# GpSimd normalises the attention probabilities, the output projection runs in three fp32r terms, the last unit runs by single graphs, and the order of work is new

## The chip, the cores and the metric

The kernel runs on all 8 cores of one Trainium2 chip. Every core does the same program on its own 16 of the 128 graphs; nothing is exchanged. The metric is the device time of the slowest core in microseconds (us).

The engines are named as in the profile: PE is TensorE's matmul and PEld its weight load, DVE is VectorE, ACT is ScalarE, POOL is GpSimd, SP issues the DMAs.

## The reference, cut to what matters

The input x is 128 graphs of 128 nodes with 256 features, all over one adjacency matrix. Four layers follow one another, each as x = layernorm(x + layer(x)). Attention has 8 heads of 32 features.

```python
# layer A: attention over neighbours, projection, an inner layernorm
q, k, v = split(x @ w_qkv)
attn = softmax(where(mask == 0, -inf, (q @ k.T) * hd ** -0.5))
o = (attn @ v) @ w_proj + b_proj
A = o + layernorm(o) * gamma + beta
# layer B: attention with biases
attn = softmax((x@Wq + bq) @ (x@Wk + bk).T / sqrt(hd) + (1 - adj) * -1e9)
B = (attn @ (x@Wv + bv)) @ Wo + bo
# layer C: graph convolution
C = norm_adj @ (x @ weight) + bias
# layer D: a max over relu of neighbour sums, which comes down to
# relu of a product with adj.T, shifted by its row maximum and b
```

## The kernel before, in words

Two graphs are a pair; a core has 8 pairs (0 to 7). A unit is one attention layer of one pair. The 16 units run as A0 A1 A2 B0 A3 B1 A4 B2 A5 B3 A6 B4 A7 B5 B6 B7; they are numbered 0 to 15, so unit 12 is A7 and 13 to 15 are B5 to B7. The convolution (C) and the pooling (D) of a pair follow its B unit in later steps.

Each engine has a function `step(u)`, a list of calls in an order written out by hand, and runs it for u = -3, -2, ... . A call is skipped where the unit that it names doesn't exist or is of the other kind. Engines meet only at semaphores; each runs its own list in order.

What one unit does, with the lines of the profile:
- `transpose_input` (L332): PE transposes x; `input_hi` (ACT, L599) and `input_lo` (DVE, L780) split it into a rounded fp32r part and the rest.
- `project` (L349, q and k) and `project_v` (L362): three fp32r terms, hi times lo, hi times hi, lo times hi, 12 matmuls of 256 columns each.
- `score_mask` (L373) writes the mask into four PSUM banks, one for each group g of heads, once `exps` of the unit before is done with them; `score` (L385) adds q k in four calls.
- `row_max` (DVE, L787), `exps` (ACT, L633, for graph b and group g, two heads in a call), which also sums the denominators.
- `probs_transpose` (L395, n = 0 to 3, each 4 transposes for one graph and half of the heads), `save_probs` (ACT, L640).
- `invert` (DVE, L793), `widen` (DVE, L800) and `scales_transpose` (PE, L405) bring 1/denominator, repeated over a head's 32 features, into the transposed layout; `save_scales` (ACT, L644) copies it out of PSUM.
- `values` (L417) multiplies transposed probabilities, not yet normalised, with v. `scale_heads` (DVE, L808) multiplies the result with the scales into oT.
- `output` (L441): oT times the projection weights, in plain fp32: 4 matmuls, which the trace shows as 8 instructions.
- An A unit goes on with `project_done`, `statistics("I")`, `norm_inside` (L875 and L882), `statistics("A")` and `normalise_a`; a B unit with `add_resid`, `statistics("B")`, `normalise_b`, `mix` (L481), `convolve` (L429), the same again for C, then `pool_product` (L500), `save_pooled`, `pool_terms`, `pool_rectify`, `pool_sum` (POOL, L1024), `statistics("D")`, `normalise_d` and a store. `normalise` is L843.
- POOL adds the residuals (L994), and computes each reciprocal root by `inverse_root` (L1029).

All small PSUM tiles go through a ring of four banks in the order in which PE takes them; PE waits for the bank of four uses ago to be emptied. The weights are loaded and split into hi and lo by ACT and DVE in the first steps, seven blocks in all. The last unit is handled like every other, two graphs at a time, and the steps simply run on to empty the pipeline.

Of the kernel before, what the change touches and what calls it, by code (L numbers as in the profile page):

```python
# [22 lines left out]
F32 = mybir.dt.float32  # L23
# [35 lines left out]
def gnn_kernel(nc, a, out, batches):  # L59
# [8 lines left out]
    def graphs(u, part):  # L68
        return range(NB)
# [10 lines left out]
    with ExitStack() as ctx:  # L80
# [18 lines left out]
        w_hi = {s: sb(f"w_hi_{s}", [P, FC, 3 * D], F32R) for s in "AB"}  # L99
        w_lo = {s: sb(f"w_lo_{s}", [P, FC, 3 * D], F32R) for s in "AB"}  # L100
# [37 lines left out]
        inv_wide = [sb(f"inv_wide{s}", [P, NB, HEADS, HD]) for s in SETS]  # L138
        scale_T = [sb(f"scale_T{s}", [P, FC, NB, P]) for s in SETS]
        pT = [sb(f"pT{s}", [P, NB, FC, GROUPS * P]) for s in SETS]  # L140
        oT = [sb(f"oT{s}", [P, FC, NB, P]) for s in SETS]
# [27 lines left out]
        weights_loaded = {name: sem(f"weights_loaded_{name}") for name in ("q_A", "kv_A", "out_A", "B", "out_B", "conv")}  # L169
# [15 lines left out]
        inv_ready = sem("inv_ready")  # L185
        scales_ready = sem("scales_ready")
# [59 lines left out]
        def some_graphs(t, u, part):  # L246

            return flat4(t)

        def mixed(u, part):  # L250
            of = bank("mix", u, part)[:]
            return of

        def head_scales(u, b, c):

            return inv_wide[u % 2][:, b, c * GROUPS:(c + 1) * GROUPS].rearrange("p h d -> p (h d)")
# [15 lines left out]
        def blk(n):  # L272
# [8 lines left out]
            (chunked(name), stage["B"][:, :, blk(n)], w_hi["B"][:, :, blk(n)], w_lo["B"][:, :, blk(n)], "B", 3)  # L281
            for n, name in enumerate(("L1_gnn_Wq", "L1_gnn_Wk", "L1_gnn_Wv"))
        ] + [(chunked("L2_gnn_weight"), stage["conv"][:], conv_hi[:], conv_lo[:], "conv", 1)]
        BLOCKS_A, BLOCKS_B = 3, 6

        steps = range(-3, last_unit + 9)
# [3 lines left out]
        def _(pe):  # L290
# [107 lines left out]
            def scales_transpose(u):  # L398

                pe.wait_ge(scales_ready, u + 1)  # L400
                to, done = take_bank("scale", u)
                for c in range(FC):
                    for b in range(NB):
                        at = (c * NB + b) * P
                        last = tr(to[:, at:at + P], head_scales(u, b, c), ident[:])  # L405
                last.then_inc(done, 1)
# [26 lines left out]
            def output(u, part=0):  # L433
                layer = units[u][0]
                if u in first_unit.values():
                    pe.wait_ge(weights_loaded[f"out_{layer}"], 16)
                pe.wait_ge(*emptied("o", u, part))
                to, done = take_bank("proj", u, part)
                for b in graphs(u, part):
                    for c in range(FC):  # L440
                        last = mm(to[:, b * D:(b + 1) * D], oT[u % 2][:, c, b, :], stage[layer][:, c, 3 * D:],  # L441
                                  start=(c == 0), stop=(c == FC - 1))
                last.then_inc(done, 1)
# [17 lines left out]
            def fold_bias():  # L461

                pe.wait_ge(*emptied("columns", 0))
                pe.wait_ge(weights_loaded["out_B"], 16)
# [38 lines left out]
            def step(u):  # L503
                if is_unit(u, "A"): score(u, 3)
                if is_unit(u - 1, "B"): probs_transpose(u - 1, 3)
                if is_unit(u - 1, "B"): scales_transpose(u - 1)
                if is_unit(u - 1, "B"): values(u - 1)
                if is_unit(u - 3, "B"): convolve(u - 3)
                if is_unit(u - 1, "A"): scales_transpose(u - 1)
                if is_unit(u - 1, "A"): values(u - 1)  # L510
                if is_unit(u - 4, "B"): pool_product(u - 4)
                if is_unit(u, "A"): project_v(u)
                if is_unit(u + 1, "B"): transpose_input(u + 1)
                if is_unit(u + 1, "A"): project(u + 1, 0, "q")
                if is_unit(u - 2, "B"): mix(u - 2)
                if is_unit(u - 1, "B"): output(u - 1)
                if is_unit(u - 1, "A"): output(u - 1)
                if is_unit(u, "B"): project_v(u)
                if is_unit(u + 1, "B"): project(u + 1, 0, "q")
                if u == 0: transpose_graph()  # L520
                if is_unit(u + 1, "B"): project(u + 1, 1, "k")
                if u == 0: fold_bias()
                if is_unit(u + 1, "A"): project(u + 1, 1, "k")
                if is_unit(u, "A"): probs_transpose(u, 0)
                if is_unit(u + 2, "A"): transpose_input(u + 2)
                if is_unit(u + 1, "A"): score_mask(u + 1)
                if is_unit(u + 1, "B"): score_mask(u + 1)
                if is_unit(u, "A"): probs_transpose(u, 2)
                if is_unit(u, "B"): probs_transpose(u, 0)
                if u == -1: spread_columns()  # L530
# [541 lines left out]
```

## Time and profile before

| what | us |
|---|---|
| median of 3 runs | 266.96 |
| lowest and highest run | 266.76, 269.0 |
| the profiled execution, its own time | 266.13 |
| its span on the slowest core (core 0) | 264.3 |
| spans of the other cores | 261.1 to 263.8 |
| PE, DVE, ACT, POOL busy | 241.5, 195.1, 193.5, 71.7 |

The span runs from the first to the last instruction of the slowest core; 1.8 us lie around it. Matmuls are pipelined, so a busy PE is not PE at its peak, and the end of a matmul is modelled. A group's mean is the duration of one instruction; instructions of one engine can overlap by a fraction, so in a row of the chain a run of them takes less than their sum.

### The profile page before, as it was taken

The page shows a single profiled execution, that of the slowest core. Times are in us where ns is not written, and L with a number is a line of the kernel's source. Part 1 is how long each engine was busy: PE and PEld are TensorE (multiplying, and loading weights), DVE is VectorE, ACT ScalarE, POOL GpSimd, SP SyncE. Part 2 cuts the span into 40 slices and gives each one's busy share as a digit, 9 for nine tenths or more (in the row PEclk, how much of TensorE's full clock was granted, in tenths as well). Part 3 has the DMA queues.
Part 4 walks back from the last instruction along what each step waited for, and adds up shares of the span by engine and source line. Part 5 has one row for each costly group of instructions (what it writes and reads, how often), then busy time and mean ns, then how long its engine had stood idle before and what let it go on. Part 6 is the DMA issues. An engine that isn't in the chain of part 4 may idle for free.

```text
span 264.3 us, 6485 instructions; the slowest of 8 cores (261.1 to 264.3 us)
## 1 busy us (share of the span) xinstructions
PE 241.5 (91%) x2362; PEld 201.6 (76%) x2377; DVE 195.1 (74%) x498; ACT 193.5 (73%) x717; POOL 71.7 (27%) x81
## 2 busy tenths in 40 slices
PE   6899999999999999999999999999999999995420
PEld 2878897978888889697978798888979897883200
DVE  0533369899848785779786978878897897789972
ACT  3238898989697968896888779786979897951230
POOL 1021004241205121502351234313341206144532
PEclk9976999999999999999999999999999999999965
DMA  5903001001001000100001000100010001001012
GB/s 152 278 21 81 0 2 43 0 2 41 2 0 42 0 4 4 40 2 0 2 0 43 4 1 0 42 2 0 4 43 0 2 0 42 1 2 41 0 40 79
DMA packets 6999, 7.04 MB, mean 27 GB/s; under 512 B 428, under 2 KB 6968, under 8 KB 6968
## 3 DMA queue, kind: packets, MB, share of 16 engines
q1 hardware_dynamic: 6968, 6.63, 8.5%
q8 instruction: 19, 0.31, 0.5%
q14 instruction: 12, 0.10, 0.1%
HBM read 4.53 MB, written 2.10 MB: 25 GB/s over the span
## 4 chain that ended last, share of the span: by engine, by line
PE 74%; ACT 12%; DVE 7%; issue 3%; DMA 2%; POOL 1%; POOLq 0%; DVEq 0%; SPq 0%; ACTq 0%
PE ring L349 15%; PE ring L395 11%; PE ring L362 9%; PE scores L385 9%; PE ring L441 7%; ACT probs L633 7%; PE ring L417 6%; PE scores L373 4%; PE ring L429 4%; PE ring L405 3%; PE ring L332 2%; DMA stage_A<-in_L_gnn_w_qkv 2%; PE ring L481 2%; PE ring L500 2%; POOL z_D L1024 1%
## 5 line engine op out<-in xcount | busy, mean ns | idle before, releaser
L633 ACT ACTIVATE probs<-scores,neg_max 128x128 f32<-128x128 f32 x256 | 90.9, 391 | 4.4 <-DVE neg_max L787 4.1
L633 ACT ACTIVATION_READ_ACCUMULATOR probs<-scores,neg_max 128x1 f32 x256 | 58.8, 230 | 0.0
L640 ACT COPY pT<-ring 128x512 f32<-128x512 f32 x64 | 37.4, 618 | 16.8 <-PE ring L395 16.8
L787 DVE TENSOR_REDUCE neg_max<-scores 128x4 f32<-128x512 f32 x64 | 41.8, 682 | 6.5 <-PE scores L385 6.3
L395 PE MATMUL ring<-ident,probs 128*128 128x128 f32 x256 | 39.2, 280 | 0.7 <-ACT kT L618 0.4
L395 PEld LDWEIGHTS ring<-ident,probs 128*128 128x128 f32 x256 | 28.5, 140 | 8.3 <-ACT kT L618 1.5
L385 PE MATMUL scores<-kT,qT 32*128 32x128 f32 x512 | 25.8, 306 | 0.3 <-ACT kT L618 0.3
L385 PEld LDWEIGHTS scores<-kT,qT 32*128 32x128 f32 x512 | 18.6, 189 | 6.4 <-issue 6.3
L780 DVE TENSOR_TENSOR xT_lo<-ring,xT_hi 128x512 fp32r<-128x512 f32 x16 | 11.1, 691 | 12.4 <-ACT xT_hi L599 12.4
L1029 POOL TENSOR_TENSOR rstd_I<-var_eps_I,minus_half 128x2 f32<-128x2 f32 x8 | 6.8, 847 | 47.1 <-DVE var_eps_I L834 47.0
L808 DVE TENSOR_TENSOR oT<-ring,scale_T 128x512 f32<-128x512 f32 x16 | 11.1, 692 | 9.8 <-ACT scale_T L644 7.8
L417 PE MATMUL ring<-pT,v 128*32 128x128 f32 x512 | 17.5, 276 | 0.0
L349 PE MATMUL ring<-xT_hi,w_lo_A 128*128 128x256 f32 x64 | 15.9, 333 | 1.6 <-DVE w_lo_A L775 1.6
L994 POOL TENSOR_TENSOR resid_A<-x_in_A,spread_B 128x512 f32<-128x512 f32 x8 | 10.1, 1271 | 26.1 <-DVE pre_sum L867 18.9
L1024 POOL TENSOR_TENSOR z_D<-pool_relu,x_in_D 128x512 f32<-128x512 f32 x8 | 10.4, 1302 | 21.4 <-ACT pool_relu L673 21.4
L441 PE MATMUL ring<-stage_B,oT 128*128 128x256 f32 x64 | 15.4, 384 | 0.0
L500 PE MATMUL ring<-x_in_D,adj_T 128*128 128x512 f32 x16 | 9.8, 696 | 6.1 <-DVE x_in_D L843 6.1
L417 PEld LDWEIGHTS ring<-pT,v 128*32 128x32 f32 x512 | 12.9, 109 | 2.9 <-issue 2.5
L441 PE MATMUL ring<-stage_A,oT 128*128 128x256 f32 x64 | 15.1, 379 | 0.0
L349 PEld LDWEIGHTS ring<-xT_hi,w_lo_A 128*128 128x128 f32 x64 | 11.4, 214 | 4.2 <-issue 2.2
L624 ACT COPY v<-ring 128x512 f32<-128x512 f32 x16 | 9.6, 597 | 6.3 <-PE ring L362 6.3
L349 PE MATMUL ring<-xT_lo,w_hi_A 128*128 128x256 f32 x64 | 14.0, 303 | 0.1
(139 smaller groups left out, 579.9 us busy)
## 6 DMA issues: line engine op xcount, KB each, us to landing
x_in_A<-in_x SPq DMA_DIRECT2D x8, 256.0 KB, 2.8
out<-result SPq DMA_DIRECT2D x8, 256.0 KB, 2.1
stage_A<-in_L_gnn_w_qkv SPq DMA_DIRECT2D x3, 256.0 KB, 4.7
stage_A<-in_L_gnn_w_proj SPq DMA_DIRECT2D x1, 256.0 KB, 6.7
stage_B<-in_L_gnn_Wq SPq DMA_DIRECT2D x1, 256.0 KB, 3.9
stage_B<-in_L_gnn_Wk SPq DMA_DIRECT2D x1, 256.0 KB, 4.4
stage_B<-in_L_gnn_Wv SPq DMA_DIRECT2D x1, 256.0 KB, 4.8
stage_B<-in_L_gnn_Wo SPq DMA_DIRECT2D x1, 256.0 KB, 5.3
```

The lines of the kernel that those rows point to most:

```text
L349: last = mm(to[:, oc * NB * P:(oc + 1) * NB * P], w[:, c, cols], x[:, c, :], start=(n == 0), stop=(n == len(terms) - 1))
L362: last = mm(to[:, b * D:(b + 1) * D], x[:, c, b * P:(b + 1) * P], w[:, c, 2 * D:3 * D], start=(n == 0), stop=(n == len(terms) - 1))
L385: last = mm(scores[g][:, at:at + P], qT[u % 2][rows, c, b, :], kT[u % 2][rows, c, b, :], start=False, stop=end)
L395: last = tr(to[:, g * P:(g + 1) * P], probs[u % 2][:, b, c * GROUPS + g, :], ident[:])
L417: last = mm(to[g * HD:(g + 1) * HD, at:at + P], v[u % 2][:, b, h * HD:(h + 1) * HD], pT[u % 2][:, b, c, g * P:(g + 1) * P], start=True, st ...
L441: last = mm(to[:, b * D:(b + 1) * D], oT[u % 2][:, c, b, :], stage[layer][:, c, 3 * D:], start=(c == 0), stop=(c == FC - 1))
L500: mm(to[:, cols], adj_T[:], flat(x_in("D", p))[:, cols], start=True, stop=True).then_inc(done, 1)
L633: last = nc.scalar.activation(probs[s][:, b, h, :], scores[g][:, slot * P:(slot + 1) * P], ACT.Exp, bias=neg_max[s][:, g, slot:slot + 1], ...
L640: nc.scalar.copy(pT[u % 2][:, n // FC, n % FC, :], bank(f"pT{n}", u)[:]).then_inc(emptied_sem(f"pT{n}", u), 1)
L780: tt(xT_lo[s][:].rearrange("p c t -> p (c t)"), bank("xT", u)[:], xT_hi[s][:].rearrange("p c t -> p (c t)").bitcast(F32), ALU.subtract).th ...
L787: nc.vector.tensor_reduce(neg_max[u % 2][:, g, :], scores[g][:].rearrange("p (n k) -> p n k", k=P), AX_X, ALU.max, negate=True).then_inc(m ...
L1024: tt(z_D[p % 2][:, of], pool_relu[:, of], x_in("D", p)[:, of], ALU.add).then_inc(z_ready["D"], 1)
```

## The change

1. `widen`, `scales_transpose`, `save_scales` and `scale_heads` are gone. `invert` runs for each graph alone, and a new `scale_probs` on POOL multiplies the probabilities in place by 1/denominator, in four calls a unit, each over 128 partitions by 4 heads by 128 columns. `probs_transpose` waits for it instead of for `exps`.
2. The values' result is split into hi and lo (`heads_hi` on ACT, `heads_lo` on DVE), and `output` runs in three fp32r terms by `by_features`, as the convolution did. For that the two projection weights are split as well: nine blocks instead of seven.
3. The last unit (15) runs from `values` on by single graphs (parts 0 and 1).
4. Every engine's list has another order. The lists run as steps up to unit 13's; what remains is written out call by call for each engine.

The core of the diff, with the order of one step where the text speaks of it:

```diff
     def graphs(u, part):
-        return range(NB)
+        return range(part, part + 1) if u == last_unit else range(NB)
...
+        def heads_and_scale(u, b, c):
+            heads = slice(c * GROUPS, (c + 1) * GROUPS)
+            by = inv_denom[u % 2][:, b, heads].rearrange("p (h o) -> p h o", o=1).to_broadcast([P, GROUPS, P])
+            return probs[u % 2][:, b, heads], by
...
-        steps = range(-3, last_unit + 9)
+        steps = range(-3, last_unit - 1)
...
             def probs_transpose(u, n):
                 b, c = divmod(n, FC)
                 to, done = take_bank(f"pT{n}", u)
+                pe.wait_ge(probs_ready[n], u + 1)
                 for g in range(GROUPS):
-                    pe.wait_ge(exp_done[g], NB * u + b + 1)
...
             def output(u, part=0):
                 layer = units[u][0]
-                pe.wait_ge(*emptied("o", u, part))
-                to, done = take_bank("proj", u, part)
-                for b in graphs(u, part):
-                    for c in range(FC):
-                        last = mm(to[:, b * D:(b + 1) * D], oT[u % 2][:, c, b, :], stage[layer][:, c, 3 * D:],
-                                  start=(c == 0), stop=(c == FC - 1))
-                last.then_inc(done, 1)
+                first_use(u, BLOCKS_A if layer == "A" else BLOCKS_B)
+                pe.wait_ge(oT_hi_ready, u + 1 + part)
+                by_features("proj", u, part, oT_hi[u % 2], oT_lo[u % 2], w_hi[layer][:, :, 3 * D:], w_lo[layer][:, :, 3 * D:],
+                            emptied("o", u, part))
...
-            def save_scales(u):
+            def heads_hi(u, part=0):
+                act.wait_ge(*filled("o", u, part))
+                nc.scalar.copy(some_graphs(oT_hi[u % 2], u, part), of_graphs("o", u, part)).then_inc(oT_hi_ready, 1)
...
-            def invert(u):
+            def invert(u, b):
                 for g in range(GROUPS):
-                    dve.wait_ge(exp_done[g], NB * (u + 1))
+                    dve.wait_ge(exp_done[g], NB * u + b + 1)
...
+            def heads_lo(u, part=0):
+                dve.wait_ge(oT_hi_ready, u + 1 + part)
+                tt(some_graphs(oT_lo[u % 2], u, part), of_graphs("o", u, part), some_graphs(oT_hi[u % 2], u, part).bitcast(F32),
+                   ALU.subtract).then_inc(emptied_sem("o", u, part), 1)
...
+            def scale_probs(u, b, c):
+                pool.wait_ge(inv_ready[b], u + 1)
+                probs_, by = heads_and_scale(u, b, c)
+                tt(probs_, probs_, by, ALU.mult).then_inc(probs_ready[b * FC + c], 1)
```

The new lists, for a step of a B unit (its A unit is the one before it) and for the following step of an A unit, in the order in which the calls run in the full stage:

```
PE    B step: project q (B), output (B before), project_v (B), project k (B), probs_transpose A 0, score_mask,
              score 0 1 2, pool_product, score 3, probs_transpose A 1 3 2, transpose_input (next A), values A,
              mix (B before), project q (next A), output A, project k (next A)
      A step: project_v (A), probs_transpose B 1, score_mask, score 0 1 2 3, convolve, probs_transpose B 0 3 2,
              transpose_input (next B), values B
ACT   B step: exps A (0,3) (0,1) (1,2), save_q B, exps A (1,1) (1,0) (1,3), save_k B, save_v B, save_probs A 0,
              save_pooled, save_probs A 1 3 2, input_hi, exps B (0,0), heads_hi A, exps B (0,1), mix_hi, exps B (0,2) (0,3)
      A step: exps B (1,1) (1,0) (1,3), save_q A, exps B (1,2), save_k A, save_v A, pool_rectify, save_probs B 1,
              exps A (0,0), save_probs B 0 3 2, input_hi, exps A (0,2), heads_hi B
DVE   B step: invert A 0, statistics B, normalise_c, invert A 1, statistics D, normalise_b, row_max B 0 1 3 2,
              input_lo, heads_lo A, normalise_d, mix_lo
      A step: pool_terms, invert B 0, project_done A, statistics I, norm_inside, invert B 1, statistics A,
              row_max A 0 2, add_resid C, row_max A 3, normalise_a, input_lo, row_max A 1, heads_lo B, statistics C, add_resid B
POOL  B step: scale_probs A (0,0) (0,1), inverse_root B, pool_sum, scale_probs A (1,1) (1,0), inverse_root D,
              residual_b, residual_c
      A step: scale_probs B (0,1) (0,0), inverse_root I, scale_probs B (1,0) (1,1), inverse_root A, residual_a,
              inverse_root C
```

In the first steps `project_v(0)` stands ahead of the scores of unit 0, and the columns and rows of the biases are spread after those scores (before: ahead of them). In the written-out end, PE has the scores of units 14 and 15 before any transposes of unit 14's probabilities; on POOL `pool_sum(last_unit - 4)` stands between the first two and the last two `scale_probs` of unit 15, and its `pool_rectify` stands on ACT behind unit 14's four `save_probs`. SP's loads keep their order.

## Rows read from the trace of the kernel before

**Rows 1.** The page, busy time by engine: us, share of the span, instructions.

```profile
PE 241.5 (91%) x2362; PEld 201.6 (76%) x2377; DVE 195.1 (74%) x498; ACT 193.5 (73%) x717; POOL 71.7 (27%) x81
```

**Rows 2.** Windows: length, then PE, PEld, DVE, ACT, POOL busy, PE clock, DMA.

```profile
65.10:91.20 26.10, 25.99 (x278) 22.22 (x280) 18.92 (x46) 21.88 (x87) 6.09 (x7) 1.00 0.04 11
91.20:204.60 113.40, 112.25 (x1168) 95.73 (x1176) 91.12 (x233) 93.09 (x352) 33.69 (x35) 1.00 0.04 11
...
230.20:264.30 34.10, 16.37 (x114) 11.02 (x112) 25.46 (x75) 9.67 (x21) 14.09 (x15) 0.83 0.09 31
```

**Rows 3.** The chain in order of time: start us, us, engine, tile, line, instructions.

```profile
13.91 0.86 PE scores L373 x4
...
147.96 0.81 PE scores L373 x3
...
176.34 0.81 PE scores L373 x3
...
180.28 0.58 PE ring L395 x4
180.87 0.44 PE ring L405 x4
...
186.40 4.27 ACT probs L633 x24
...
193.85 0.88 PE scores L385 x24
...
196.33 1.06 PE ring L500 x2
...
198.71 1.73 PE ring L441 x8
200.44 1.39 PE ring L362 x12
```

**Rows 4.** Groups by line, DVE and ACT: busy us, mean ns, idle before.

```profile
L808 DVE TENSOR_TENSOR oT<-ring,scale_T 128x512 f32<-128x512 f32 x16 | 11.1, 692 | 9.8 <-ACT scale_T L644 7.8 <-PE ring L417 2.0
L800 DVE COPY inv_wide<-inv_denom 128x512 f32<-128x512 f32 x16 | 6.8, 425 | 0.4
L793 DVE RECIPROCAL inv_denom<-denom 128x16 f32<-128x16 f32 x16 | 4.0, 252 | 8.3 <-ACT probs L633 8.3
L644 ACT COPY scale_T<-ring 128x512 f32<-128x512 f32 x16 | 9.7, 604 | 3.3 <-PE ring L405 3.3
```

**Rows 5.** Groups by line, POOL.

```profile
L1024 POOL TENSOR_TENSOR z_D<-pool_relu,x_in_D 128x512 f32<-128x512 f32 x8 | 10.4, 1302 | 21.4 <-ACT pool_relu L673 21.4
L1029 POOL TENSOR_TENSOR rstd_I<-var_eps_I,minus_half 128x2 f32<-128x2 f32 x8 | 6.8, 847 | 47.1 <-DVE var_eps_I L834 47.0
L1029 POOL TENSOR_TENSOR rstd_C<-var_eps_C,minus_half 128x2 f32<-128x2 f32 x8 | 5.6, 704 | 17.3 <-DVE var_eps_C L834 17.1
```

**Rows 6.** Timelines of DVE and POOL near 193 us; line L843, ns min/median/max.

```profile
193.10 1.69 DVE L843 TENSOR_SCALAR result<-z_D,mean_var_D,rstd_D 128x256 f32<-128x256 f32 x2
193.05 1.27 POOL L994 TENSOR_TENSOR resid_B<-x_in_B,spread_C 128x512 f32<-128x512 f32 x1
L843 DVE TENSOR_SCALAR result<-z_D,mean_var_D,rstd_D x4: 401/402/1370, 166.3 to 194.4; 128x256 f32<-128x256 f32 x4
```

**Rows 7.** Timeline of DVE, one A unit's norm_inside: start us, us.

```profile
148.66 0.88 DVE L882 SCALAR_TENSOR_TENSOR z_A<-centred,rstd_I,pre_sum 128x256 f32<-128x256 f32 x2 [0.25 <-DVE centred L875]
```

**Rows 8.** The head: the masks of units 1 and 2 in the chain; one window.

```profile
28.44 0.81 PE scores L373 x3
...
40.28 0.94 PE scores L373 x3
21.00:24.00 3.00, 3.00 (x16) 3.00 (x16) 0.57 (x1) 2.38 (x12) 0.00 (x0) 0.52 0.56 155
```

**Rows 9.** Timelines: unit 13's mask, the last exponentials, the last result.

```profile
190.80 0.81 PE L373 MATMUL scores<-mask_B,ident_bf 128*128 128x512 bf16 x3
...
230.17 0.35 ACT L633 ACTIVATION_READ_ACCUMULATOR probs<-scores,neg_max 128x1 f32 x1
...
260.98 0.73 DVE L843 TENSOR_SCALAR result<-z_D,mean_var_D,rstd_D 128x256 f32<-128x256 f32 x2 [0.82 <-POOL rstd_D L1029]
```

More of the change, by code:

```diff
@@ new lines, in _ @@
+            probs_transpose(last_unit - 2, 3)
+            score(last_unit - 1, 1)
+            score(last_unit - 1, 3)
+            probs_transpose(last_unit - 2, 2)
+            values(last_unit - 2)
+            transpose_input(last_unit)
+            convolve(last_unit - 4)
+            output(last_unit - 2)
+            project(last_unit, 0, "q")
+            project(last_unit, 1, "k")
+            score_mask(last_unit)
+            score(last_unit, 0)
+            score(last_unit, 2)
+            score(last_unit, 1)
@@ new lines, in _ @@
+            score(last_unit, 3)
+            mix(last_unit - 2)
+            project_v(last_unit - 1)
+            project_v(last_unit)
+            pool_product(last_unit - 4)
+            convolve(last_unit - 2)
+            probs_transpose(last_unit - 1, 1)
+            probs_transpose(last_unit - 1, 0)
+            probs_transpose(last_unit - 1, 3)
+            probs_transpose(last_unit - 1, 2)
+            probs_transpose(last_unit, 1)
+            values(last_unit - 1)
+            probs_transpose(last_unit, 0)
@@ new lines, in _ @@
+            output(last_unit - 1)
+            values(last_unit)
+            probs_transpose(last_unit, 3)
+            probs_transpose(last_unit, 2)
+            pool_product(last_unit - 2)
+            output(last_unit)
+            values(last_unit, 1)
+            mix(last_unit - 1)
+            output(last_unit, 1)
+            convolve(last_unit - 1)
+            mix(last_unit, 1)
+            mix(last_unit)
+            convolve(last_unit)
+            pool_product(last_unit - 1)
+            convolve(last_unit, 1)
@@ L576, in step @@
                     p = units[u - STORE_LAG][1]
[L577 removed]
+                    for part in range(NB if u - STORE_LAG == last_unit else 1):
                         of = span(u - STORE_LAG, part)
@@ L585, in _ @@
             for n in range(2):
-                stores = sum(1 for p in range(n, pairs, 2))
+                stores = sum(NB if p == pairs - 1 else 1 for p in range(n, pairs, 2))
                 sp.wait_ge(result_stored[n], 16 * stores)
@@ new lines, in _ @@
+            invert(last_unit - 2, 1)
+            statistics("A", last_unit - 3)
+            pool_terms(9)
+            row_max(last_unit - 1, 3)
+            normalise_a(last_unit - 3)
+            row_max(last_unit - 1, 0)
+            row_max(last_unit - 1, 2)
+            heads_lo(last_unit - 2)
+            input_lo(last_unit)
+            add_resid("C", "conv", last_unit - 4)
+            row_max(last_unit - 1, 1)
+            statistics("C", last_unit - 4)
+            add_resid("B", "proj", last_unit - 2)
@@ new lines, in _ @@
+            invert(last_unit - 1, 0)
+            statistics("B", last_unit - 2)
+            normalise_c(last_unit - 4)
+            normalise_b(last_unit - 2)
+            invert(last_unit - 1, 1)
+            row_max(last_unit, 1)
+            row_max(last_unit, 0)
+            row_max(last_unit, 2)
+            row_max(last_unit, 3)
+            mix_lo(last_unit - 2)
+            statistics("D", 9)
+            invert(last_unit, 0)
+            add_resid("C", "conv", last_unit - 2)
+            pool_terms(last_unit - 4)
```

479 lines of the change are left out of this document (306 added, 173 removed).

## The prediction, made before the changed kernel was run

> **What bounds the kernel now.** I read the busy table first. TensorE is busy for 241.5 of 264.3 us and GpSimd for 71.7 [rows 1]. Busy shares are means, so I went to the stages. In the four pairs of units between 91.2 and 204.6 us TensorE is busy for 112.25 of 113.40 us, DVE for 91.12, ACT for 93.09 and GpSimd for 33.69 [rows 2]. There TensorE's own work sets the pace, and nothing else is full. After 230.2 us it is the other way: 34.1 us pass with TensorE busy for 16.37 and DVE for 25.46 [rows 2].
>
> The chain in order of time confirms the first stage: from one A unit's mask (147.96) to the next (176.34) it is TensorE nearly throughout, 28.38 us for a pair (one B unit, one A unit) [rows 3]. The chain's one ACT stretch is the B half's exponentials, 12 of them in 4.27 us, 0.36 each, so 0.71 for one call of `exps` and 5.7 for a unit [rows 3]. Per pair ACT works 93.09/4 = 23.3 us and DVE 22.8 [rows 2]. So a lighter TensorE can gain up to some 5 us a pair before ACT is full.
>
> **The change, part by part.**
>
> *Scales leave TensorE.* `scales_transpose` costs 0.44 us behind other transposes, and four transposes behind other work cost 0.58 [rows 3]. I take 0.5 a unit.
>
> *Output projection.* Eight fp32 instructions take 1.73 us; twelve fp32r ones, the same form as in `project_v`, take 1.39 [rows 3]. That is 0.34 less a unit. Together TensorE loses 0.84 a unit, 1.7 a pair: 28.4 becomes 26.7. The new order also runs all four `score` calls of an A unit, and three transposes with the input's, in a row. Three score calls in a row cost 0.88, and a set of transposes in a run costs 0.44 against 0.58 behind something else [rows 3]. Some six such switches a pair fall away, at about 0.15 each: 0.9. The floor is 25.8.
>
> *ACT and DVE.* `save_scales` (0.60) becomes `heads_hi`, a copy of the same size, so ACT has no change. DVE loses `widen` (0.43) and pays a second reciprocal of 0.25; `scale_heads` (0.69) becomes a subtract of the same shape [rows 4]. Two more weight blocks are split, once, by ACT and DVE. I cost these at nothing: in the steady stage TensorE's work and, below, GpSimd's hide them. With that cover gone DVE would gain 0.2 a unit.
>
> *GpSimd takes the normalisation.* Four multiplies of 128x512 a unit. No row shows this multiply; the nearest are the sums of the same size, 1.30 us for z_D [rows 5]. In-place and with a broadcast operand it could hardly be under the 0.85 that a two-column `rstd_I` takes [rows 5]; a multiply that shares its ports could take twice the sum's time. I take 1.28, as the shape is the sum's. 64 of them are 82 us: GpSimd goes to some 154 us, 19 of 27 a pair. It isn't full, but it is in the chain: transposes now wait for `probs_ready`, so exponentials, reciprocal, multiply, transpose are in series.
>
> I walk one pair with these durations, the zero at the B unit's mask.
>
> B half: `add_resid` (0.69) of the output that TensorE made ahead of v, k and one set of transposes (1.39 + 1.39 + 0.44 = 3.2 before zero) stands before `invert(A,0)`. The sum is ready at -2.5, the reciprocal at -2.3, the multiplies of graph 0 at -1.0 and 0.3. GpSimd then has `inverse_root` (0.7) and `pool_sum` (1.3) [rows 5] before the multiplies of graph 1, which end at 3.6 and 4.9. TensorE has mask 0.86, scores 0.88, pool product 1.06 [rows 3], the last score 0.4 and one set of transposes 0.6: it wants the third set at 3.8 and the fourth at 4.25. **Stall 0.65.** The rest of the half is 9.1 (values, mix, q, output, k of the next unit, its v, a set of transposes): the A mask starts near 13.9.
>
> A half: ACT must copy the fourth set (5.3) and the next input before the B unit's exponentials, which begin near 6.2; four calls of 0.71 and two copies of 0.60 bring graph 0 to 10.2, four more and one copy graph 1 to 13.6. The reciprocal for graph 0 stands behind `pool_terms`, two passes of 0.69 that begin after the B unit's last DVE work, and ends near 11.1, the multiplies at 12.4 and 13.7. `project_done` and `statistics` of the A unit run on DVE in that time. Now `inverse_root("I")` is behind them on GpSimd: 0.85, to 14.5. DVE stands in `norm_inside` for it, then z_A takes 0.88 [rows 7], and only then comes `invert(B,1)`, though graph 1's exponentials ended at 13.6. It ends at 15.7, the multiplies at 17.0 and 18.3. TensorE has mask, scores, convolution and a set, and wants the next set at 17.8. **Stall 0.55.** What is late next is `row_max` of the A unit, which is behind the same DVE chain: it delays ACT's first exponentials by about 1.5, inside ACT's slack (27.0 less 23.3).
>
> So a pair takes 25.8 + 0.65 + 0.55 = 27.0. DVE's normalisations meet a busy GpSimd: one pair of 0.40 us instructions took 1.69 us, as the first lasted 1.37 while a GpSimd sum ran from 193.05 to 194.32 [rows 6]. That is up to 1 us a collision, mostly in DVE's slack; I add 0.3. **27.3, 1.1 less than 28.4.** Bounds: 25.8 with no stall, 29.3 where two collisions a pair fall in the chains.
>
> The Trainium skill, "GPSIMD Engine Reference", section "Key points", says that GpSimd shares its SBUF interfaces with VectorE and that DVE instructions in a 2-port mode or with two SBUF inputs contend; the 1.37 us row agrees for the first kind, and no run here shows a `centred` or z_A against a GpSimd multiply. By that rule each of these would pay as well, and the pair would lie nearer the upper bound.
>
> *The head.* `project_v(0)` moves ahead of the scores and the bias spreading behind them. Unit 1's mask starts at 28.44 now; between 21 and 24 us the granted clock is 0.52, the 1.2 GHz level, after a stretch of small matmuls [rows 8]. Earlier exponentials bring that mask to about 26 (0 to 4 us earlier, as the clock falls or not). The A-only steps then pay: 11.84 from unit 1's mask to unit 2's [rows 8] becomes 12.6, since 0.84 less work meets the same stalls. Sum for the head: -1.
>
> *The tail.* From unit 13's mask (190.80) to the last exponential is 39.7 us, and to the last result 70.9 [rows 9]. Walked through the new lists, the last unit's scores no longer wait between the transposes of unit 14, and its last exponential comes some 3 us sooner. From there DVE has some 26 us of listed work, where now it has 25.46 after 230.2. Single graphs shorten each step of the last unit (0.4 for 0.69), but `pool_sum(last-4)` stands before the last two multiplies and waits for ACT, which costs 4. I take -3 in all; bounds -6 and +2.
>
> **The sum.** Head -1; the pair up to 91.2 (26.1 long, without pooling) -1; three and a half pairs at -1.1, -4; tail -3. Together -9. The profiled execution took 266.1 us (span 264.3 and 1.8 around it), 0.8 under the median of 266.96, within the runs' spread. 266.1 - 9 = **257 us**.
>
> **Rivals.**
>
> *No stalls.* TensorE keeps 25.8 a pair, 2.6 less: the four and a half pairs give -11, head -2, tail -4, so 249. For it: now TensorE waits for hardly anything, 1.15 us in 113.40 [rows 2]. Against: the walk leaves GpSimd late by 0.6 twice a pair even at a sum's price.
>
> *GpSimd's chain becomes the bound: slower.* Place: reciprocal to fourth multiply in either half. Every 0.1 that a multiply takes beyond 1.28 moves the fourth by 0.4 in either half. From 1.1 us more a pair, a multiply of 1.42, or one collision as in [rows 6] inside each chain, the pair is back at 28.4. At the upper bound, 29.3, the pairs give +4 and the A-only steps +2, the tail +1: 273 less what the head gains, 271.
>
> *The gain is given back in the tail.* The pairs give -5 and the tail +2 or +3, as DVE is full and halves cost more than they save (two of 0.4 for one of 0.69): 264 to 265.
>
> *The output projection doesn't get cheaper,* if splitting o on ACT and DVE makes TensorE wait after `values`: mix and q lie between (2.3 us) and cover the copy of 0.60 and the subtract of 0.69, so I give it little; price 0.5 a unit, 265.
>
> **Chances.** Forecast (stalls eat a third): 0.46. No stalls: 0.24. GpSimd bound: 0.15. Given back in the tail, or the projection waiting: 0.15. Range 248 to 268, which leaves out the worst of the slow case and a little on the fast side. About 1% (2.7 us) is what a measurement can tell from none. Faster (under 264.3): the first two, 0.70, and a little of the last, 0.73. Within 1%: 0.16. Slower: 0.11. The likeliest case alone spans 253 to 262.
>
> **What would show it.** TensorE without the L405 transposes, output at 1.4 us a unit; masks of A units about 27.3 apart; waits of the probs transposes for GpSimd's multiplies near 1.2 a pair, under the third and fourth set; z_A waiting for rstd_I; GpSimd near 154 us; multiplies of 1.28; normalisations of DVE over 0.41 on average. A multiply above 1.5, or waits above 2.5 a pair, would prove the forecast wrong on the slow side; masks 26 apart on the fast side.

## The result and the profile after

The changed kernel takes 252.48 us (median of 4 runs, 251.71 to 253.67), the kernel before 267.12 beside it: a ratio of 0.944, 95% interval 0.938 to 0.950. It is faster by 14.6 us, where 9 to 10 were forecast. The profiled execution took 253.67 us with a span of 251.7. Executions in which the cores of one die show a lower granted clock and take longer (275.54 us once with the 160-column fill below, 279.33 once with the multiplies first) are left out of the medians and ratios.

The page, busy time by engine, answers to [rows 1]:

```profile
PE 226.9 (90%) x2379; PEld 190.6 (76%) x2379; DVE 199.1 (79%) x509; ACT 191.4 (76%) x722; POOL 139.3 (55%) x150
```

TensorE has 14.6 us less work. GpSimd has 67.6 us more, not 82. Two windows, from unit 6's mask to unit 13's and from 208 us to the end, answer to [rows 2]:

```profile
90.30:181.20 90.90, 90.90 (x1033) 79.45 (x1031) 81.72 (x205) 79.05 (x309) 55.67 (x58) 1.00 0.04 14
208.00:251.70 43.70, 27.34 (x247) 21.07 (x246) 36.53 (x106) 20.40 (x64) 28.39 (x32) 0.89 0.09 31
```

In the pairs TensorE is busy for all of the 90.90 us; the view of the waits has no wait of TensorE in that stretch. The chain of one pair, B half and then the start of the A half, answers to [rows 3]:

```profile
129.28 0.86 PE scores L378 x4
130.15 0.88 PE scores L390 x24
131.03 1.05 PE ring L491 x2
...
132.52 1.46 PE ring L400 x12
133.98 0.44 PE ring L337 x4
134.41 1.01 PE ring L413 x32
...
137.93 1.41 PE ring L425 x12
...
142.13 0.44 PE ring L400 x4
142.57 0.43 PE scores L378 x2
```

The three sets of transposes (L400 x12) follow the scores with no gap: the multiplies are there in time (how closely, the first experiment shows). The scales' transposes are gone and the output projection (L425 x12, after q) takes 1.41. The groups of GpSimd and DVE, which answer to [rows 4 to 6]:

```profile
L1181 POOL TENSOR_TENSOR probs<-probs,inv_denom 128x512 f32<-128x512 f32 x64 | 65.4, 1042 | 51.8 <-DVE inv_denom L889 51.8
L1189 POOL TENSOR_TENSOR z_D<-pool_relu,x_in_D 128x512 f32<-128x512 f32 x7 | 9.0, 1293 | 2.3 <-ACT pool_relu L709 2.3
L927 DVE TENSOR_SCALAR x_in_D<-z_C,mean_var_C,rstd_C 128x256 f32<-128x256 f32 x16 | 10.0, 664 | 0.2 <-POOL rstd_C L1194 0.2
L966 DVE SCALAR_TENSOR_TENSOR z_A<-centred,rstd_I,pre_sum 128x256 f32<-128x256 f32 x16 | 7.0, 482 | 2.0 <-DVE centred L959 2.0
```

The multiply takes 1.04 us, a sum of the same size still 1.29.

By stage, for both kernels and for the experiments below: each number is the median over the eight cores of the distance between the starts of two masks in the timelines (the last one up to the core's span). The row from unit 9 to 11 is a pair after the stalls of the two runs with fills have built up; the mean of three takes in the pairs before it.

| us | before | changed | multiply_late1 | multiply_late2 | output_fp32 | scales_back | whole_last |
|---|---|---|---|---|---|---|---|
| to unit 1's mask | 25.3 | 26.5 | 26.4 | 26.1 | 26.5 | 26.3 | 26.2 |
| unit 1 to 4 | 36.8 | 36.9 | 37.8 | 41.1 | 39.0 | 38.4 | 36.9 |
| unit 4 to 6 | 26.1 | 24.8 | 25.6 | 28.1 | 25.4 | 26.3 | 24.8 |
| one pair (mean of three, unit 6 to 12) | 28.37 | 26.02 | 26.74 | 28.75 | 26.94 | 27.63 | 26.02 |
| one pair, unit 9 to 11 | 28.38 | 26.03 | 27.05 | 29.16 | 26.95 | 27.63 | 26.02 |
| unit 6 to 13 | 99.6 | 90.8 | 93.6 | 100.5 | 94.1 | 96.5 | 90.8 |
| tail, unit 13's mask to the end | 74.7 | 70.5 | 74.0 | 78.7 | 71.5 | 78.4 | 77.3 |

The gain lies in the pairs (-8.7 from unit 6 to 13, -1.3 from 4 to 6) and in the tail (-4.2). The head gave nothing.

### The profile page after: what moved, and what is told of

Read it like the earlier page. It is cut to its first block, busy times and chain, and to the rows that moved or that the text cites. A ratio compares the mean times of both kernels' runs of the same rounds, so it can differ in the third digit from the quotient of the medians.

```text
span 251.7 us, 6603 instructions; the slowest of 8 cores (245.8 to 251.7 us)
## 1 busy us (share of the span) xinstructions
PE 226.9 (90%) x2379; PEld 190.6 (76%) x2379; DVE 199.1 (79%) x509; ACT 191.4 (76%) x722; POOL 139.3 (55%) x150
## 4 chain that ended last, share of the span: by engine, by line
PE 64%; DVE 12%; ACT 8%; POOL 6%; issue 4%; DMA 3%; SPq 1%; POOLq 0%; DVEq 0%
PE ring L354 15%; PE ring L400 9%; PE ring L425 9%; PE ring L367 7%; PE scores L390 6%; PE ring L413 5%; ACT probs L669 4%; PE scores L378 4%; POOL probs L1181 4%; DMA stage_A<-in_L_gnn_w_qkv 3%; PE ring L491 3%; PE ring L337 2%; PE ring L472 2%; ACT pT L676 1%; DVE neg_max L883 1%
## 5 line engine op out<-in xcount | busy, mean ns | idle before, releaser
L1181 POOL TENSOR_TENSOR probs<-probs,inv_denom 128x512 f32<-128x512 f32 x64 | 65.4, 1042 | 51.8 <-DVE inv_denom L889 51.8
L669 ACT ACTIVATION_READ_ACCUMULATOR probs<-scores,neg_max 128x1 f32 x256 | 71.6, 280 | 0.0
L400 PE MATMUL ring<-ident,probs 128*128 128x128 f32 x256 | 34.8, 276 | 2.7 <-POOL probs L1181 1.4
L400 PEld LDWEIGHTS ring<-ident,probs 128*128 128x128 f32 x256 | 27.9, 140 | 5.8 <-issue 2.3
L390 PE MATMUL scores<-kT,qT 32*128 32x128 f32 x512 | 20.5, 287 | 0.8 <-ACT kT L654 0.7
L1194 POOL TENSOR_TENSOR rstd_C<-var_eps_C,minus_half 128x2 f32<-128x2 f32 (+1 forms) x9 | 6.1, 676 | 22.4 <-DVE var_eps_C L918 22.3
L491 PE MATMUL ring<-x_in_D,adj_T 128*128 128x512 f32 (+1 forms) x18 | 9.6, 617 | 5.1 <-DVE x_in_D L927 5.1
L354 PE MATMUL ring<-xT_hi,w_hi_A 128*128 128x256 f32 x64 | 14.1, 305 | 0.0
L354 PE MATMUL ring<-xT_hi,w_lo_B 128*128 128x256 f32 x64 | 13.2, 287 | 0.0
L354 PE MATMUL ring<-xT_lo,w_hi_B 128*128 128x256 f32 x64 | 13.2, 287 | 0.0
L1189 POOL TENSOR_TENSOR z_D<-pool_relu,x_in_D 128x512 f32<-128x512 f32 (+1 forms) x9 | 10.5, 1166 | 4.3 <-ACT pool_relu L709 4.3
```

The costliest lines, as they stand in the source:

```text
L354: last = mm(to[:, oc * NB * P:(oc + 1) * NB * P], w[:, c, cols], x[:, c, :], start=(n == 0), stop=(n == len(terms) - 1))
L390: last = mm(scores[g][:, at:at + P], qT[u % 2][rows, c, b, :], kT[u % 2][rows, c, b, :], start=False, stop=end)
L491: mm(to[:, cols], adj_T[:], flat(x_in("D", p))[:, cols], start=True, stop=True).then_inc(done, 1)
L669: last = nc.scalar.activation(probs[s][:, b, h, :], scores[g][:, slot * P:(slot + 1) * P], ACT.Exp, bias=neg_max[s][:, g, slot:slot + 1], ...
L1181: tt(probs_, probs_, by, ALU.mult).then_inc(probs_ready[b * FC + c], 1)
```

## Experiments

**A dearer multiply.** On GpSimd a fill of scratch columns ahead of each multiply, 160 or 512 columns:

```diff
                 pool.wait_ge(inv_ready[b], u + 1)
+                nc.gpsimd.memset(idle[:, at:at + 160], 0.0)
                 tt(probs_, probs_, by, ALU.mult)
```

> Edit: on GpSimd a fill of 160 scratch columns stands ahead of each of the 64 multiplies, after the same wait. By the rows of the other fills (0.10 us for 2 columns, 0.20 for 128) it should take some 0.23 us, so that a multiply with its fill costs 1.27 to 1.32 us where the multiply alone took 1.04: the price that the prediction had assumed. Theory 1 (reciprocal, four multiplies, transposes are in series and the measured chain has only some 0.3 us to spare): the stalls of the prediction's walk come back, 1.0 to 1.3 us a pair, so A masks 27.0 to 27.3 apart instead of 26.0, TensorE waits for the multiplies at the third and fourth set, and the end at 256 to 258 us instead of 252.5. Rival (the multiply's price does not matter, as GpSimd has 7 us a pair of free time and the chain has slack): pairs stay at 26.0 to 26.2 and the end within 1 us of 252.5.

> Edit: the same with 512 scratch columns, some 0.5 us a fill, so about 1.55 us a multiply with its fill. Theory 1: each 0.1 us on a multiply moves the fourth of a half by 0.4, so 0.27 more than in the run with 160 columns gives up to 1.1 us more a half, 2.2 a pair: A masks 28.5 to 29.5 apart, the end at 263 to 270 us, and the whole gain of the change is gone. Rival (slack): pairs within 1 us of 26.0, the end below 257. A third way: DVE's instructions beside a busier GpSimd get slower and these set the pair; then DVE's mean durations rise and TensorE waits for DVE rather than for the multiplies.

Measured: 261.07 us (ratio 0.976, 0.968 to 0.984) with 160 columns and 278.07 (1.044, 1.034 to 1.054) with 512, both above the ranges expected. The fills take 0.233 and 0.533 us, but they overlap with the multiplies, so the durations can't be added. From the first start to the last end, two multiplies take 2.04 us in the changed kernel, and 2.40 and 2.99 with their fills (medians, core 0): 1.02, 1.20 and 1.50 for one. The pair of units 9 to 11 grows by 1.0 and by 3.1. In the pairs of the second run the one wait of TensorE is

```profile
PE ring L402 <- POOL probs L1186: 8.2, 9, 1.4
```

(us in total, times, longest), and the window over the same stretch shows that this is all of TensorE's idle time:

```profile
96.10:196.70 100.60, 92.39 (x1032) 79.69 (x1031) 90.95 (x207) 79.47 (x309) 68.78 (x86) 1.00 0.05 12
```

The chain of the first run, in an A half, shows the way of the stall:

```profile
113.92 0.20 DVE inv_denom L891
...
115.26 0.67 DVE stats_I L912 x2
...
116.67 0.31 POOL rstd_I L1199
116.98 0.41 DVE centred L961
...
118.03 0.48 DVE z_A L968
118.51 0.12 DVE inv_denom L891
...
118.69 0.23 POOL idle L1185
118.92 1.00 POOL probs L1186
...
120.09 1.01 POOL probs L1186
...
121.23 1.06 PE ring L402 x8
```

This is the A half as the prediction walked it, link by link: the second reciprocal stands behind `norm_inside`, which waits for `rstd_I`, and TensorE waits for the last two multiplies. Once built up, its waits for the multiplies are 0.41 us in an A half and 0.26 in a B half (core 0). So the rival "the price doesn't matter" falls. From 1.20 to 1.50 the pair takes 2.1 us more for 0.30 us on each of its eight multiplies (2.4 us): nearly all of it arrives. From 1.02 to 1.20, 1.0 of 1.4 us does. Drawn back along the steeper line, the stalls begin near 1.06 us, and the pair of the kernel before, 28.4, would be reached near 1.39 (estimates from these three prices and pairs). So the changed kernel stands close to the edge. Its own trace agrees, in an A half (GpSimd, then TensorE, core 0):

```profile
142.80 2.04 POOL L1181 TENSOR_TENSOR probs<-probs,inv_denom 128x512 f32<-128x512 f32 x2 [1.16 <-DVE inv_denom L889]
144.57 1.48 PE L400 MATMUL ring<-ident,probs 128*128 128x128 f32 x12
```

The last multiply ends at 144.84, and the second of the three sets, which needs it, starts at 145.00. Between such an end and a set that waited for it 0.13 us pass in the chain above (121.10 to 121.23), so hardly anything is to spare. A fill is not quite a slower multiply: DVE, too, is busier (90.95 us in that window, 81.72 in the changed kernel's), so the runs show the upper side of what the price does.

**The output projection in plain fp32 again.** o goes to one fp32 tile, the rest as changed:

```diff
-                by_features("proj", u, part, oT_hi[u % 2], oT_lo[u % 2], w_hi[layer]..., w_lo[layer]..., emptied("o", u, part))
+                last = mm(to[:, b * D:(b + 1) * D], oT[u % 2][:, c, b, :], stage[layer][:, c, 3 * D:], ...)
```

> Edit: the output projection alone goes back to plain fp32, eight instructions a unit; o is copied to one fp32 tile, the subtract stays on DVE as load. Theory 1 (TensorE is full in the pairs): 1.73 instead of 1.41 us for a unit, so +0.33 a unit, +0.65 a pair, A masks 26.6 to 26.7 apart; with 4.5 pairs and the A-only steps of the head 16 units x 0.33 = 5.3 us at most, the end at 256 to 258. Rival (the pair is held by GpSimd's or DVE's chain as much as by TensorE): less than +1.5 us.

Measured: 260.01 us (0.973, 0.968 to 0.979), a pair of 26.94. The pairs hand on all of it, as theory 1 says, and more than expected: of the two projections of a pair, in the chain,

```profile
127.12 1.97 PE ring L437 x8
...
141.00 1.73 PE ring L437 x8
```

the first takes 1.97. Together 3.70 against 2.82 for the fp32r form, +0.88; the pair grew by 0.92. The A-only steps lost 2.2: their three projections take 1.96 to 1.97 us each (core 5), 1.7 more than three of 1.41, and TensorE waits there for `x_in_B` for 1.2 us instead of 0.3.

**The order of work alone.** The functions of the kernel before, in the changed kernel's order, last unit whole:

```diff
-                if is_unit(u - 1, "A"): scale_probs(u - 1, 0, 0)      # GpSimd, and the other calls of it
...
+                if is_unit(u - 1, "A"): scales_transpose(u - 1)       # TensorE, ahead of values
...
+                if is_unit(u - 1, "A"): widen(u - 1)                  # DVE, behind the reciprocal
```

> Edit: the mathematics of the kernel before (scales widened by DVE, transposed by TensorE, copied by ACT, applied to the heads by DVE, fp32 output projection, no multiply of the probabilities on GpSimd) in the new order of work, with the last unit done whole; the transposes of the scales stand right before the values. Theory 1 (the gain is TensorE's lighter work, 1.7 us a pair, and fewer switches 0.9): A masks 27.5 to 28.0 apart, the end 9 to 14 us later than the changed kernel's 252.5, at 261 to 267. Rival (the order of work is what gained): pairs of 26.0 to 26.5 and the end at 253 to 257.

Measured: 268.98 us (1.007, 1.004 to 1.010). The order alone makes the kernel no faster. It does shorten the pair, 28.37 to 27.63, but its tail is 78.4 us, which is why the end lies above the 261 to 267 expected. In its chain the work that the change takes away is back in each half (the second 0.44 is not shown):

```profile
125.91 0.44 PE ring L405 x4
...
128.96 1.78 PE ring L441 x8
...
143.09 1.73 PE ring L441 x8
```

Two sets of transposes of 0.44, and 3.51 for the projections instead of 2.82: 1.57 us, against 1.61 between the two pairs. So the pair's 2.35 us are 0.74 from the order, 0.88 from the scales and 0.69 from the projection.

**The last unit whole.** Each pair of single calls becomes one, at the later one's place:

```diff
-        return range(part, part + 1) if u == last_unit else range(NB)
+        return range(NB)
```

> Edit: the last unit is done whole again (both graphs in one call, each at the place of the later of its two single calls), all else as in the changed kernel. Theory 1 (single graphs let the two halves of the last unit's chain overlap, which was a part of the prediction's -3 for the tail): from unit 13's mask to the end 2 to 4 us longer than the 70.4 us of the changed kernel, the end at 254.5 to 256.5. Rival (DVE's listed work sets the tail, and two halves of 0.4 cost more than one of 0.69): the end within 1 us of 252.5 or earlier. Pairs stay at 26.0 in either case.

Measured: 259.63 us (0.969, 0.965 to 0.973), a tail of 77.3. Single graphs are worth 6.8 us in this order, about twice what theory 1 gave them. The order without them has a longer tail than before (77.3 against 74.7).

**The A half's stall taken out of the head.** Where an A unit follows an A unit, the second reciprocal ahead of `norm_inside`:

```diff
+                if is_unit(u - 1, "A"): invert(u - 1, 1)
                 if is_unit(u - 2, "A"): norm_inside(u - 2)
-                if is_unit(u - 1, "A"): invert(u - 1, 1)
```

> Edit: in the steps where an A unit follows an A unit (only in the head) DVE does the reciprocal of graph 1 ahead of norm_inside of the unit before; the pairs are as they were. Theory 1 (the prediction's A-half stall: the reciprocal stands behind norm_inside, which waits for rstd_I, and TensorE then waits for the multiplies; 1.4 us of such waits in the head of the changed kernel): these waits go, unit 4's mask comes 0.7 to 1.5 us sooner, the end at 251 to 252. Rival (something else, such as row_max behind the same chain or ACT's copies, is late right after): no change within 0.5 us.

Measured: 257.32 us (0.962, 0.957 to 0.967): unit 1 to 4 takes 41.6 us instead of 36.9, all else is as it was. Both theories missed. The timelines of DVE and GpSimd in the first such step, the changed kernel first (core 0):

```profile
36.26 2.04 POOL L1181 TENSOR_TENSOR probs<-probs,inv_denom 128x512 f32<-128x512 f32 x2 [4.95 <-DVE inv_denom L889]
36.69 0.68 DVE L951 TENSOR_TENSOR pre_sum<-ring,resid_A 128x512 f32<-128x512 f32 x1
37.28 0.74 DVE L910 BATCH_NORM_STATS2 stats_I<-att_out 128x6 f32<-128x256 f32 x2
...
38.42 0.88 DVE L959 SCALAR_TENSOR_TENSOR centred<-att_out,mean_var_I,spread_A 128x256 f32<-128x256 f32 x2
39.56 0.88 DVE L966 SCALAR_TENSOR_TENSOR z_A<-centred,rstd_I,pre_sum 128x256 f32<-128x256 f32 x2 [0.26 <-DVE centred L959]
40.63 2.04 POOL L1181 TENSOR_TENSOR probs<-probs,inv_denom 128x512 f32<-128x512 f32 x2 [1.16 <-DVE inv_denom L889]
```

and with the reciprocal first (core 0):

```profile
38.52 0.20 DVE L889 RECIPROCAL inv_denom<-denom 128x8 f32<-128x8 f32 x1 [0.79 <-ACT probs L669]
38.65 1.61 DVE L959 SCALAR_TENSOR_TENSOR centred<-att_out,mean_var_I,spread_A 128x256 f32<-128x256 f32 x2
40.29 1.54 DVE L966 SCALAR_TENSOR_TENSOR z_A<-centred,rstd_I,pre_sum 128x256 f32<-128x256 f32 x2
38.81 2.35 POOL L1181 TENSOR_TENSOR probs<-probs,inv_denom 128x512 f32<-128x512 f32 x2 [0.28 <-DVE inv_denom L889]
```

DVE now stands 0.79 us for ACT's exponentials with `norm_inside` behind it, and then `centred` and z_A run beside the multiplies and take 1.61 and 1.54 instead of 0.88 each. Counted from unit 1's mask (27.1 in the changed kernel, 26.5 here) unit 0's z_A is ready 2.0 us later, and unit 2's row maxima stand behind it. The place behind `norm_inside` keeps the two apart. That begins the loss; the rest follows from it: between 26 and 68 us TensorE (core 0) waits 1.7 us for `x_in_B` and 2.1 for `xT_lo`, where in the changed kernel it waits 1.4 for multiplies and 0.3 for `x_in_B`, and behind the second wait the granted clock is 0.55 from 60.9 to 64.6. From unit 3's mask to unit 4's it takes 15.4 us at a mean granted clock of 0.89, and 13.4 on the two cores that have 1.00 there; the changed kernel takes 11.8.

**`project_v` of unit 0 behind the scores, as before.**

```diff
-                if is_unit(u, "A"): project_v(u)
+                if is_unit(u, "A") and u: project_v(u)
...
                 if is_unit(u, "A"): score(u, 3)
+                if u == 0: project_v(u)
```

> Edit: project_v of unit 0 alone goes back behind the unit's scores on TensorE, and its copy behind the first exponentials on ACT, as it stood before. Theory 1 (from the first projection to unit 1's mask TensorE works without a gap in the chain, so an order of the same work gives nothing): unit 0's mask 1.3 us sooner, unit 1's mask where it was, the end within 1 us of 252.5. Rival (the prediction's: what bounds the head is how early the first exponentials start): unit 1's mask 1 to 2 us sooner or later, and the end with it.

Measured: 256.77 us (0.958, 0.954 to 0.962). Unit 0's mask comes sooner (13.5 for 14.4), but unit 1's at 30.8 instead of 26.5, a miss of both theories. With the copy of v behind the exponentials, TensorE waits for a bank of the ring; its waits from 8 to 47 us (core 0):

```profile
PE ring L448 <- ACT v L661: 1.6, 1, 1.6
```

After that wait TensorE runs at the lower level, here the windows of that run (core 0):

```profile
21.00:23.00 2.00, 0.68 (x2) 0.62 (x3) 1.91 (x4) 1.76 (x8) 0.00 (x0) 0.91 0.00 0
23.00:25.00 2.00, 2.00 (x6) 1.07 (x4) 0.00 (x0) 0.00 (x0) 0.00 (x0) 0.50 0.03 8
...
27.00:29.00 2.00, 2.00 (x11) 2.00 (x11) 0.66 (x3) 2.00 (x12) 0.00 (x0) 0.50 0.34 112
```

The granted clock is 0.50, the 1.2 GHz level, from 23 to 29 us; core 0 of the changed kernel has 1.00 there, but its core 5 also has 0.50 from 25 to 27. So this run tests the copy's place as much as the projection's, and doesn't settle what bounds the head.

**The multiply's price by itself.** Twelve operations of 128x512 on GpSimd after the last result, with DVE idle:

```diff
+            for n in range(2):
+                priced_tt(probs_, probs_, by, ALU.mult)            # and five other kinds
```

> Edit: after the last result GpSimd alone does twelve more operations of 128x512, two of each kind, each waiting for the one before: the kernel's own multiply (in place, one value of inv_denom for 128 elements), the same into another tile, a multiply of two full operands into another tile, the same in place, a sum of two full operands, a sum in place with the inv_denom operand. Theory 1 (the operand of one value for 128 elements is what makes the multiply 1.04 us where the sums take 1.27 to 1.30): first, second and sixth kind 1.04, third to fifth 1.27 or more. Rival A (in place is cheaper): first, fourth and sixth 1.04, the others 1.27. Rival B (a multiply is cheaper than a sum): first to fourth 1.04, the sums 1.27. The time of the kernel is longer by these operations, some 15 us, and says nothing.

Measured, in the timeline of GpSimd (two of a kind to a line, each with its wait):

```profile
248.78 2.16 POOL L1269 TENSOR_TENSOR probs<-probs,inv_denom 128x512 f32<-128x512 f32 x2 [0.53 <-DVE result L929]
251.02 2.16 POOL L1269 TENSOR_TENSOR idle<-probs,inv_denom 128x512 f32<-128x512 f32 x2
253.26 2.60 POOL L1269 TENSOR_TENSOR idle<-probs 128x512 f32<-128x512 f32 x2
255.94 2.60 POOL L1269 TENSOR_TENSOR probs<-probs 128x512 f32<-128x512 f32 x2
258.62 2.60 POOL L1269 TENSOR_TENSOR idle<-probs 128x512 f32<-128x512 f32 x2
261.30 2.16 POOL L1269 TENSOR_TENSOR probs<-probs,inv_denom 128x512 f32<-128x512 f32 x2
```

The last line is a sum, and as cheap as the multiplies: what counts is the operand with one value for 128 elements (1.04 us each by the groups), not the operation and not the place. Two full operands cost 1.26.

The Trainium skill, "GPSIMD Engine Reference", section "3.1 Elementwise — side-by-side cycle accounting", puts an operation of two inputs at about 2.6 cycles an element, as both share a read port; at the 1.2 GHz used there 512 elements are 1.11 us before dispatch (an estimate). The 1.26 of two full operands agrees with that; the 1.04 with the repeated value is cheaper, and here the measurement decides.

**The tail.** Three edits, each beside the kernel before, and the changed kernel again: the last two multiplies ahead of `residual_b(last)` and `pool_sum(last-4)` and the last reciprocal ahead of `normalise_d(9)`; two normalisations of D on ACT; both together with three more calls moved.

```diff
+            scale_probs(last_unit, 1, 1)
+            scale_probs(last_unit, 1, 0)
             residual_b(last_unit)
...
             pool_sum(last_unit - 4)
-            scale_probs(last_unit, 1, 1)
-            scale_probs(last_unit, 1, 0)
```

> Edit: in the tail GpSimd does the last two multiplies ahead of residual_b(last) and pool_sum(last-4), and DVE does the last reciprocal ahead of normalise_d(9). Theory 1 (the prediction's: pool_sum ahead of the last two multiplies is on the path and costs some 4 us; in the changed kernel's trace the last exponential ends at 217.4 and the last multiply at 223.8): the last multiply ends 2 to 4 us sooner and the end comes 1.5 to 3 us sooner, 249.5 to 251. Rival (after 208 us DVE is busy 36.5 of 43.7 us and its list sets the end whatever GpSimd does): the end within 1 us of 252.5.

> The changed kernel itself, beside the run that follows, as what that one is compared with: every theory expects a ratio of 0.944 to 0.95 and 70.4 to 71 us from unit 13's mask to the end.

> Edit: in the tail two of DVE's normalisations of D (units last-4 and last-2, 0.65 us each) are done by ACT instead, which stands idle there for 4.5 and 1.5 us; GpSimd makes the shift that ACT needs, two operations of two columns each, where it is idle. Theory 1 (found in the run with the multiplies first: the last multiplies came 2.5 us sooner and the end did not, so from the last exponentials DVE's list sets the end): the time from unit 13's mask to the end 1.0 to 1.3 us shorter than in the changed kernel. Rival (the end is set by the last unit's chain from its own multiplies on, whichever engine does the rest): no change within 0.3 us.

> Edit: the run with two normalisations of D on ACT, and the last two multiplies first on GpSimd (ahead of the reciprocal root of C, residual_b(last) and pool_sum(last-4)), and what made the earlier run with the multiplies first wait put away: DVE does the statistics of D of unit last-4 only after the subtract of the last unit's heads, and ACT copies the heads of unit last-1 ahead of pool_rectify(last-4). Theory 1 (the tail is the last unit's chain through all engines, and the earlier run lost its 2.5 us where DVE stood 1.8 us for pool_sum(last-4)): the last multiply ends 3 to 4 us sooner after unit 13's mask than the 42.6 us of the changed kernel, and the tail of 70.5 us becomes 68 to 69.5. Rival (the 27 us after the last multiply hold as much of DVE's listed work for units last-4 to last-1 as before, only in another order): the tail stays at 70.0 to 71 us.

The last two columns are medians over the cores:

| | ratio to before (95%) | last multiply ends, after unit 13's mask | tail |
|---|---|---|---|
| changed | 0.947 (0.943 to 0.951) | 42.5 | 70.5 |
| multiplies first | 0.949 (0.945 to 0.953) | 40.1 | 71.8 |
| two normalisations on ACT | 0.946 (0.943 to 0.949) | as changed | 70.7 |
| both | 0.947 (0.944 to 0.950) | 39.8 | 71.5 |

The multiplies came 2.4 to 2.7 us sooner and the end later by about 1; 1.3 us less of DVE's work did nothing. In the first run DVE stood 1.81 us for `pool_sum(last-4)`, whose statistics are next in its list. In the last run that wait is gone, and the normalisation of C meets the GpSimd sums that now run there (core 0):

```profile
219.48 2.65 DVE L947 TENSOR_SCALAR x_in_D<-z_C,mean_var_C,rstd_C 128x256 f32<-128x256 f32 x2
219.41 1.29 POOL L1171 TENSOR_TENSOR resid_B<-x_in_B,spread_C 128x512 f32<-128x512 f32 x1
220.66 1.32 POOL L1207 TENSOR_TENSOR z_D<-pool_relu,x_in_D 128x512 f32<-128x512 f32 x1
```

2.65 us for two, where two take 0.73 undisturbed. So neither the last multiplies nor DVE's load by itself sets the end. Which links do was not settled, and no version beat the changed kernel.

## Why the prediction was right or wrong

*TensorE bounds the pairs, and lighter work there is the gain: right.* Scales -0.5 a unit: 0.44. Projection -0.34: 0.32 to 0.37 by the rows of the order-only run. Fewer switches -0.9 a pair: the order alone gave 0.74. The floor of 25.8 is 26.02.

*"I take 1.28, as the shape is the sum's": the mis-sized term.* It is 1.04, above the bound of 0.85 but a fifth under the value taken, because one operand repeats. On it stood the stalls of 0.65 and 0.55, which are 0 in the pairs. The added 0.3 for collisions is 0 too: DVE's normalisations did get slower (0.66 for 0.47 in x_in_D), inside its slack. So the pair is 2.35 shorter and not 1.1; masks 26 apart are the sign that the prediction itself names for having missed on the fast side. Over three and a half pairs that is 4.4 us (3.5 x 1.25), the size of the whole miss, 257 against 252.5. That the rest about cancels is luck: by the stage table the head came out 2.3 worse than forecast, the tail 1.2 better.

*The mechanism of the stall: right in place and, by the runs with fills, roughly in size.* At 1.20 for a multiply and its fill both halves stall where the walk has it. TensorE's waits are smaller (0.41 and 0.26 for 0.55 and 0.65), but the pair comes to 27.05, and along the steeper line to 27.6 at 1.28 (an estimate), for the 27.3 forecast; and the gain would be gone near 1.39, close to the 1.42 stated. Yet with these fills the kernel takes 261, not 257: the tail then saves 0.7 and not 3, and the stretch up to unit 4's mask loses 2 instead of saving 1. At its own price the forecast's sum was too low. The rival "no stalls" (249, at 0.24) described the pairs better than the forecast did.

*The head, -1: wrong.* Unit 1's mask came 1.2 later by the cores' medians (0.7 when the changed kernel ran again) and unit 1 to 4 took as long as before. The step that failed is "earlier exponentials bring that mask to about 26": `project_v` stands ahead of unit 0's mask, which is later for it (14.4 for 13.7), and from there to unit 1's mask the chain is TensorE's own work, so the exponentials' start doesn't set it. The 28.44 that the step starts from belongs to a core with a granted clock of 0.77 in that stretch; the median of the eight is 25.3. The clock, which the prediction had left open, matters as much: from unit 0's mask to unit 1's, cores 0 and 5 of the changed kernel show

```profile
17.16:27.13 9.97, 9.97 (x94) 8.11 (x92) 4.43 (x9) 7.96 (x38) 3.33 (x3) 1.00 0.10 29
17.19:28.71 11.52, 11.52 (x94) 9.66 (x93) 4.63 (x10) 9.21 (x41) 3.93 (x4) 0.85 0.08 25
```

Three of its cores have 1.00 there and take 10.0 us. In the kernel before five have it, at 11.2 to 11.4 us. Why more cores of the changed kernel fell to the lower level was not shown.

*The tail, -3: near in sum (-4.2, or -2.9 between the two profiled cores), not in all its parts.* The last exponential does come 3.4 sooner after unit 13's mask (36.4 us for 39.8), where the walk had 3; behind it both kernels take about as long (34.1 and 34.9). `pool_sum(last-4)` ahead of the last multiplies "costs 4": they do end 6.2 us after the last exponential, but starting them sooner gave nothing. The single graphs brought 6.8, the order without them cost 2.6.

*ACT and DVE at nothing, the projection not waiting: right in the pairs,* where the view of the waits is empty for TensorE. GpSimd is at 139 and not 154 us, by the multiply's price alone (64 x 0.24 = 15).

## What to carry to other kernels

Price an elementwise operation by its operands, not by its shape alone, and keep the cheaper bound in play: 0.24 us on one kind of instruction was half of this forecast's gain. Work moved to another engine in series with TensorE has a cliff: free up to a price (here about 1.06 us, with the multiply at 1.02), and beyond it nearly every added tenth arrives, eight times a pair. Such a price is read from the first start to the last end, as durations overlap, and from a pair that repeats. An order of work fits the work it was made for: the order alone was 0.7% slower, and single calls moved out of it cost up to 4.7 us.

## What the runs showed of the hardware

A GpSimd operation slows some DVE instructions and not others. Beside multiplies `centred` and z_A (two inputs from SBUF) take 1.61 and 1.54 instead of 0.88, and normalisations 2.65 beside sums instead of 0.73. In the lines above `pre_sum`, which reads PSUM, and the statistics keep their 0.68 and 0.74 beside a multiply. The multiplies lose less: 2.35 for two instead of 2.04.

The Trainium skill, "GPSIMD Engine Reference", section "8. Key points", names exactly DVE instructions in a 2-port mode or with two SBUF inputs as those that contend; for the second kind, left open in the prediction, the 1.61 agrees. By that rule `centred` and z_A would have cost more in the pairs, but the order keeps them clear of the multiplies there (482 ns in the mean, as before).
